# Retention scores of a ViT tower: one product over 128 channels against two over 64 on the two halves of the array's rows

## The chip, the cores and the metric

The kernel runs on one core of one Trainium2 chip, in one launch. The metric is device time in microseconds of that launch; lower is better. A kernel's figure is the median of its runs, and a profile of one execution stands beside it.

## The reference, cut to what matters

The tower has five stages, one after the other: patch tokens, attention, expert-choice layer, retention, top-2 expert layer. The change is in retention. For each of B = 128 images, with S = 65 tokens, D = 128 channels, H = 8 heads of DH = 16 channels, it computes:

```
Q = xpos(einsum('bsd,hde->bhse', X, W_Q), False)
K = xpos(einsum('bsd,hde->bhse', X, W_K), True)
V = einsum('bsd,hde->bhse', X, W_V)
scores = einsum('bhse,bhte->bhst', Q, K)
p = softmax(scores, axis=-1) * Dmat
Y = einsum('bhst,bhte->bhse', p, V)      # then a norm per head
out = (swish(X @ W_G) * Yn) @ W_O
```

All of it is in fp32.

## The kernel before, in words

`retention` (line 852) works through NG = 32 groups of G = 4 images. Each engine has its own program, written out by hand as a list of steps that `ticks` (line 54) turns into a software pipeline: in each tick every step of an engine's list runs once, in the order of the list, for the group that lies as many ticks back as the number beside the step says. So the order of the work on an engine never changes, and a step that waits holds back all that stands behind it in its engine's list. A tick is one group's worth of every step. Steps are tied across engines by semaphores (`wait`, line 72).

PE's list for one tick (its last lines in the function) is: `score(0)`, `make_q`, `turn_p(1)`, `mix(0)`, `turn_y`, `score(1)`, `make_k`, `turn_p(2)`, `mix(1)`, `score(2)`, `make_v`, `turn_p(3)`, `mix(2)`, `out`, `score(3)`, `turn_p(0)`, `mix(3)`, `turn_x`. The number in brackets is the image j in the group.

How the scores are made: queries are kept with channels on partitions, `qt` is [128 channels, 4 x 65]. Keys are spread out into `km`, [128 channels, G, 8 heads, 65]: for each head a block of 65 columns which is zero except in that head's own 16 channels, so one product over all 128 channels gives the scores of one head. ScalarE writes it in `mask_k` (L1071) in pieces of 32 channels; head h has the channels 16h to 16h + 15. `score(j)` (L1157 to L1168) makes two products (L1165): weights are the 65 columns of `qt` of image j, the moving operand is 260 columns of `km` (heads 0 to 3, then heads 4 to 7). They go to `p_s[:, 0]` and `p_s[:, 1]`, which lie in two banks of PSUM; `p_s` exists once. The profile shows each fp32 product of this kernel as two LDWEIGHTS and two MATMUL records, so a `score(j)` has four MATMUL records.

Around it:
- VectorE's `shift(j)` waits for `scored`, takes the maxima (L954, `t_neg`), then subtracts them (L957, `t_lg`) and with that gives `p_s` free for the next `score`. ScalarE takes the exponential (L1095), VectorE sums it (L966), GpSimd multiplies by the decay (L1038), PE transposes (`turn_p`, L1176 and L1177), ScalarE copies (L1103, L1104), and PE multiplies with the values (`mix(j)`: L1189 over 8 rows of the array, L1192 over 128).
- `make_q` (L1139, L1140), `make_k` (L1144, L1145) and `make_v` (L1152, L1153, and L1155 for the gate) are products over 128 channels. In `make_v`, L1152 gives the same 64 tokens twice, to partitions 0 to 63 and 64 to 127 of PSUM, as two products of 64 output rows each, and L1153 a product with 8 output rows.
- `out` (L1207) is the last projection; `turn_x` (L1132) transposes the next group's input and waits for the VectorE step `add` (L1004); ScalarE's `keep_x` (L1062) copies it out once in each tick, and its start marks a tick below. VectorE's `rotate_k` (L936, L937, `t_ks`) frees the banks that `make_v` writes to.

Outside retention no line is touched. Two other stretches are spoken of: the routing of the expert-choice layer (L669 to L688) and its dense layers after it.

Of the kernel before, what the change touches and what calls it, by code (L numbers as in the profile page):

```python
# [25 lines left out]
S = NP + 1  # L26
D = 128
# [10 lines left out]
W = G * S  # L38
# [33 lines left out]
def wait(eng, sem, n):  # L72

    if isinstance(n, int) and n <= 0:
        return
    eng.wait_ge(sem, n)  # L76
# [775 lines left out]
def retention(nc, io, st):  # L852
# [8 lines left out]
    with ExitStack() as ctx:  # L861
# [9 lines left out]
        qt = [m.sb(f"t_qt{i}", [D, W]) for i in range(2)]  # L871
        km = [m.sb(f"t_km{i}", [D, G, NH, S]) for i in range(2)]
# [17 lines left out]
        p_s, p_t, p_vc = m.ps("t_ps", [S, 2, 512]), m.ps("t_pt", [2 * NP, NH // 2 + 1, S]), m.ps("t_pvc", [NH, G, D])  # L890
# [13 lines left out]
        with nc.Block() as block:  # L904
# [219 lines left out]
            def _(pe):  # L1124
# [32 lines left out]
                def score(j):  # L1157
                    def step(g, p, j2):
                        n = g * G + j
                        if j == 0:  # L1160
                            pe.wait_ge(s["q_ready"], g + 1)
                            pe.wait_ge(s["km_ready"], 2 * g + 2)
                        wait(pe, s["shifted"], n)
                        for i in range(2):
                            last = nc.tensor.matmul(p_s[:, i, 0:W], qt[p][:, j * S:(j + 1) * S],  # L1165
                                                    km[p][:, j, i * 4:i * 4 + 4, :].rearrange("p a b -> p (a b)"), start=True, stop=True)
                        last.then_inc(s["scored"], 1)
                    return step  # L1168

# [550 lines left out]
```

## Time and profile before

| | |
|---|---|
| median of 3 runs | 1851.85 us |
| lowest, highest | 1828.7, 1853.7 us |
| profiled execution, its own time | 1851.38 us |
| its span in the profile | 1849.6 us |
| retention's steady part in the span | about 680 to 1280 us |
| busy in the span | PE 88%, VectorE (DVE) 76%, ScalarE (ACT) 53%, GpSimd (POOL) 46% |

How to read it: a row of a timeline gives start and length in us, engine, line, operation, written tile and read tiles, shape, count of records merged, and in brackets the idle time of the engine before it with what ended it. PE is the matrix engine's products, PEld its weight loads. "128\*65" behind MATMUL is rows by columns of the array in use, and after it stands the moving operand. PEclk is the clock granted to TensorE as a share of 2.4 GHz, so 0.50 is 1.2 GHz. Ends of matmuls are modelled; their starts are the better guide.

### The profile page before, as it was taken

How to read it: one execution, taken by the hardware profiler on the slowest of the kernel's cores; microseconds unless marked ns; L12 is line 12 of the kernel's file. 1: busy time of each engine (PE TensorE's matmuls, PEld its weight loads, DVE VectorE, ACT ScalarE, POOL GpSimd, SP SyncE). 2: the span in 40 equal slices, each digit the busy share in tenths (PEclk: the TensorE clock that was granted, in tenths of full speed). 3: DMA queues.
4: the chain of work that ended last, by engine and by line, in shares of the span. 5: the costliest groups of instructions: out<-in, count | busy, mean ns of one | idle time of the engine just before them, and what ended most of it. 6: DMA issues, size and time to landing. Idle time of an engine off the chain costs nothing. (4 is left out here: it accounts for less than half of the span.)

```text
span 1849.6 us, 30402 instructions
## 1 busy us (share of the span) xinstructions
PE 1636.5 (88%) x9734; PEld 1245.7 (67%) x9734; DVE 1414.1 (76%) x2591; ACT 985.9 (53%) x2056; POOL 848.3 (46%) x764
## 2 busy tenths in 40 slices
PE   6999977876989959899998989998586899999999
PEld 5777756765974936566565566566486777777777
DVE  6888868875744868999889898987434687877886
ACT  5766735542323435555555554553111687787876
POOL 0000001114840026777676676776310576766765
PEclk9999989995559979999889898896555899999999
DMA  9898800002430000000000000000100444444442
GB/s 352 333 340 341 332 6 0 0 1 71 110 100 0 1 17 1 1 1 0 0 0 0 0 0 0 0 0 1 46 0 4 110 93 101 95 104 99 94 100 51
DMA packets 68739, 134.30 MB, mean 73 GB/s; under 512 B 26574, under 2 KB 39391, under 8 KB 62376
## 3 DMA queue, kind: packets, MB, share of 16 engines
q1 hardware_dynamic: 68648, 133.15, 24.4%
q8 instruction: 49, 0.80, 0.2%
q14 instruction: 42, 0.34, 0.1%
HBM read 124.31 MB, written 8.82 MB: 72 GB/s over the span
## 5 line engine op out<-in xcount | busy, mean ns | idle before, releaser
L1495 POOL TENSOR_TENSOR n_hsp<-n_hs,n_hsp 128x512 fp32r<-128x512 f32 (+1 forms) x204 | 276.7, 1359 | 144.6 <-ACT n_hsp L1558 138.5
L1514 DVE TENSOR_TENSOR n_hs<-n_ph,n_gate 128x512 f32<-128x512 f32 (+1 forms) x272 | 175.8, 660 | 84.7 <-ACT n_ph L1552 77.2
L1578 PE MATMUL n_ph<-n_xs,n_w 128*128 128x512 f32 (+1 forms) x816 | 232.1, 394 | 7.7 <-DMA n_b<-in_b2m 5.8
L1578 PE MATMUL n_py<-n_hsp,n_w 128*128 128x512 f32 (+1 forms) x816 | 226.3, 386 | 0.3 <-POOL n_hsp L1495 0.2
L1038 POOL TENSOR_TENSOR t_pd<-t_ex,decay 65x512 f32<-65x512 f32 x128 | 191.1, 1493 | 32.6 <-ACT t_ex L1095 32.6
L1552 ACT ACTIVATE n_ph<-n_ph,n_b 128x512 f32<-128x512 f32 (+1 forms) x272 | 174.5, 642 | 52.5 <-PE n_ph L1578 51.8
L1049 POOL TENSOR_TENSOR t_rs<-t_ve,minus_half 65x16 f32<-65x16 f32 x64 | 187.5, 2931 | 26.0 <-DVE t_ve L988 25.8
L404 POOL TENSOR_TENSOR a_pr<-a_ex,a_inv 65x260 f32<-65x260 f32 x32 | 19.7, 615 | 391.6 <-DVE a_inv L387 391.6
L137 DVE TENSOR_TENSOR tok_xl<-tok_x,tok_xh 128x2560 fp32r<-128x2560 f32 (+2 forms) x80 | 171.7, 2179 | 23.9 <-ACT tok_xh L131 23.2
L1578 PEld LDWEIGHTS n_ph<-n_xs,n_w 128*128 128x128 f32 x816 | 149.5, 192 | 49.0 <-DVE n_hs L1514 14.1
L1558 ACT CAST n_hsp<-n_hs 128x512 fp32r<-128x512 f32 (+1 forms) x272 | 162.0, 596 | 25.9 <-DVE n_hs L1514 24.2
L1578 PEld LDWEIGHTS n_py<-n_hsp,n_w 128*128 128x128 f32 x816 | 150.7, 188 | 32.8 <-issue 0.7
L1165 PE MATMUL t_ps<-t_km,t_qt 128*65 128x260 f32 x512 | 154.8, 430 | 12.5 <-DVE t_lg L957 8.1
L131 ACT CAST tok_xh<-tok_x 128x2560 fp32r<-128x2560 f32 x64 | 134.7, 2126 | 45.2 <-PE p_emb L187 41.9
L1103 ACT COPY t_pt<-t_pt 128x260 f32<-128x260 f32 x128 | 47.9, 374 | 207.4 <-PE t_pt L1177 207.4
L185 PE MATMUL p_emb<-tok_xh,tok_w 128*128 128x512 f32 (+1 forms) x304 | 124.4, 409 | 14.5 <-DVE tok_xl L137 14.5
L1071 ACT ACTIVATE t_km<-t_kt,head_mask 32x260 f32<-32x260 f32 x256 | 116.5, 502 | 21.3 <-POOL t_kt L1031 19.7
L954 DVE TENSOR_REDUCE t_neg<-t_ps 65x8 f32<-65x520 f32 x128 | 87.9, 687 | 51.4 <-PE t_ps L1165 51.1
L187 PE MATMUL p_emb<-tok_xh,tok_w 128*128 128x512 f32 (+1 forms) x304 | 119.9, 394 | 0.0
L186 PE MATMUL p_emb<-tok_xl,tok_w 128*128 128x512 f32 (+1 forms) x304 | 119.6, 394 | 0.0
L1520 DVE TENSOR_TENSOR n_hsp<-n_hs,n_hsp 128x512 fp32r<-128x512 f32 (+1 forms) x68 | 113.6, 1671 | 0.5 <-ACT n_hsp L1558 0.5
L1095 ACT ACTIVATE t_ex<-t_lg 65x520 f32<-65x520 f32 x128 | 81.4, 636 | 40.5 <-DVE t_lg L957 38.9
(218 smaller groups left out, 3578.8 us busy)
## 6 DMA issues: line engine op xcount, KB each, us to landing
tok_x<-in_patches SPq DMA_DIRECT2D x48, 1280.0 KB, 5.8
n_gate<-gates_by_expert SPq DMA_DIRECT2D x60, 512.0 KB, 4.9
tok_x<-in_patches SPq DMA_DIRECT2D x16, 768.0 KB, 5.2
weighted_rows<-r_woh SPq DMA_DIRECT2D x16, 260.0 KB, 3.5
selt<-weighted_rows SPq DMA_DIRECT2D x16, 260.0 KB, 3.0
out<-n_ho SPq DMA_DIRECT2D x32, 130.0 KB
n_gate<-gates_by_expert SPq DMA_DIRECT2D x8, 320.0 KB, 5.6
r_idxb<-chosen_rows SPq DMA_DIRECT2D x16, 130.0 KB
```

The source lines that it names most:

```text
L131: last = op(out[:, 0:n, :], *[t[:, 0:n, :] for t in ins])
L137: return nc.vector.tensor_tensor(out, full, high, ALU.subtract)
L185: nc.tensor.matmul(p_emb[g % 2][:], w[0][0:k, c0 + c, :], high, start=c0 + c == 0, stop=False)
L187: last = nc.tensor.matmul(p_emb[g % 2][:], w[1][0:k, c0 + c, :], high, start=False, stop=c0 + c == KC)
L1038: nc.gpsimd.tensor_tensor(pd[j][:].rearrange("p (a b) c -> p a b c", a=2), ex[j][:, :, :, 1:S], decay[:, :, :, 1:S], ALU.mult)
L1049: nc.gpsimd.tensor_tensor(rs[:, c], ve[:, c], st["minus_half"][:, c], ALU.pow).then_inc(s["rs_ready"], 1)
L1165: last = nc.tensor.matmul(p_s[:, i, 0:W], qt[p][:, j * S:(j + 1) * S], km[p][:, j, i * 4:i * 4 + 4, :].rearrange("p a b -> p (a b)"), star ...
L1495: nc.gpsimd.tensor_tensor(hsp[n % HB][1][:, c], hs[n % HS][:, c], hsp[n % HB][0][:, c], ALU.subtract).then_inc(low_by_pool, 1)
L1514: nc.vector.tensor_tensor(hs[n % HS][:, c], p_h[n % 4][:, c], gate[e // 2][:, e % 2, c], ALU.mult).then_inc(scaled, 1)
L1552: nc.scalar.activation(p_h[n % 4][:, c], p_h[n % 4][:, c], ACT.Gelu, bias=b1[:, n % NI:n % NI + 1]).then_inc(gelu_done, 1)
L1558: nc.scalar.copy(hsp[n % HB][0][:, c], hs[n % HS][:, c]).then_inc(high_done, 1)
L1578: ins = nc.tensor.matmul(out, w[i], x[j], start=first and i + j == 0, stop=last and i == 1)
```

## The change

`score(j)` takes, for heads 0 to 3, only channels 0 to 63 of `qt` and `km`, and for heads 4 to 7 only channels 64 to 127. What is left out was zero in `km`. Nothing else changes: the same two products per image in the program, with the same 65 weight columns and 260 moving columns each, over 64 rows of the array in place of 128, the first on rows 0 to 63, the second on rows 64 to 127.

```diff
                         for i in range(2):
-                            last = nc.tensor.matmul(p_s[:, i, 0:W], qt[p][:, j * S:(j + 1) * S],
-                                                    km[p][:, j, i * 4:i * 4 + 4, :].rearrange("p a b -> p (a b)"), start=True, stop=True)
+                            rows = slice(i * D // 2, (i + 1) * D // 2)
+                            last = nc.tensor.matmul(p_s[:, i, 0:W], qt[p][rows, j * S:(j + 1) * S],
+                                                    km[p][rows, j, i * 4:i * 4 + 4, :].rearrange("p a b -> p (a b)"), start=True, stop=True)
                         last.then_inc(s["scored"], 1)
```

## Rows read from the trace of the kernel before

**Rows 1.** The page: busy by engine, and granted clock in 40 slices.
```profile
PE 1636.5 (88%) x9734; PEld 1245.7 (67%) x9734; DVE 1414.1 (76%) x2591; ACT 985.9 (53%) x2056; POOL 848.3 (46%) x764
...
PEclk9999989995559979999889898896555899999999
```

**Rows 2.** Windows: the steady part, then four ticks by the start of L1062.
```profile
core 0: us, PE busy (x) PEld busy (x) DVE busy (x) ACT busy (x) POOL busy (x), PEclk, DMA share, GB/s
680.00:1280.00 600.00, 546.63 (x3875) 358.03 (x3874) 529.69 (x1001) 316.21 (x805) 426.59 (x374) 0.90 0.00 0
1029.89:1052.76 22.87, 21.34 (x125) 13.96 (x125) 17.46 (x34) 9.98 (x27) 13.94 (x12) 0.70 0.00 0
1052.76:1071.31 18.55, 16.62 (x129) 10.84 (x127) 17.51 (x34) 10.30 (x27) 14.02 (x12) 0.99 0.00 0
1071.31:1089.84 18.53, 17.05 (x127) 11.37 (x126) 17.46 (x34) 10.21 (x28) 13.95 (x12) 0.92 0.00 0
1089.84:1108.39 18.55, 16.63 (x129) 10.72 (x127) 17.52 (x34) 10.30 (x28) 14.04 (x12) 1.00 0.00 0
```

**Rows 3.** VectorE's timeline: the fourth scores' wait, tick at 2.4 GHz, then tick with 1.2.
```profile
1060.96 0.41 DVE L937 TENSOR_TENSOR t_ks<-t_pm,sin_k 128x260 f32<-128x260 f32 x1
...
1067.94 0.70 DVE L954 TENSOR_REDUCE t_neg<-t_ps 65x8 f32<-65x520 f32 x1 [0.62 <-PE t_ps L1165]
...
1049.39 0.70 DVE L954 TENSOR_REDUCE t_neg<-t_ps 65x8 f32<-65x520 f32 x1 [2.76 <-PE t_ps L1165]
```

**Rows 4.** PE's timeline at 2.4 GHz: scores, make_v, out, scores, turn_x.
```profile
1056.08 1.09 PE L1165 MATMUL t_ps<-t_km,t_qt 128*65 128x260 f32 x4
...
1061.42 0.44 PE L1152 MATMUL t_pm<-wv,t_xt 128*64 128x128 f32 x4 [0.18 <-DVE t_ks L937]
1061.79 0.38 PE L1153 MATMUL t_pvc<-wv,t_xt 128*8 128x128 f32 x2
1062.11 0.44 PE L1152 MATMUL t_pm<-wv,t_xt 128*64 128x128 f32 x4
...
1065.95 1.07 PE L1207 MATMUL t_pm<-wo,t_u 128*65 128x128 f32 x8
1066.86 1.04 PE L1165 MATMUL t_ps<-t_km,t_qt 128*65 128x260 f32 x4
1067.74 0.41 PE L1176 MATMUL t_pt<-ident,t_pd 65*128 65x65 f32 x4
...
1070.10 0.43 PE L1132 MATMUL t_pm<-ident,t_xn 65*128 65x65 f32 x4 [0.96 <-DVE h L1004]
```

**Rows 5.** PE's timeline at one instant, 1061.50: which products have started.
```profile
1061.42 0.33 PE L1152 MATMUL t_pm<-wv,t_xt 128*64 128x128 f32 x2 [0.18 <-DVE t_ks L937]
```

**Rows 6.** PE's timeline at 1.2 GHz, in the tick from 1029.89.
```profile
1034.85 1.94 PE L1165 MATMUL t_ps<-t_km,t_qt 128*65 128x260 f32 x4
1036.59 1.07 PE L1144 MATMUL t_pm<-t_xt,wk 128*128 128x260 f32 x2
...
1042.42 0.70 PE L1152 MATMUL t_pm<-wv,t_xt 128*64 128x128 f32 x4
```

**Rows 7.** Windows: the long fall, before and in a short one, routing, dense layers.
```profile
1029.90:1043.30 13.40, 13.12 (x57) 8.55 (x56) 10.79 (x22) 5.05 (x14) 6.96 (x7) 0.50 0.00 0
1067.40:1070.80 3.40, 2.44 (x24) 1.77 (x23) 2.83 (x5) 2.30 (x8) 3.40 (x2) 1.00 0.00 0
1070.80:1074.20 3.40, 3.40 (x12) 2.10 (x10) 3.24 (x7) 0.86 (x2) 2.40 (x4) 0.50 0.00 0
463.00:520.00 57.00, 57.00 (x378) 57.00 (x377) 44.38 (x201) 17.96 (x47) 46.12 (x75) 0.50 0.42 108
566.00:600.00 34.00, 34.00 (x81) 15.11 (x80) 14.71 (x20) 13.74 (x20) 0.00 (x0) 1.00 0.00 0
```

**Rows 8.** Lines of PE by shape in the routing, 463 to 520.
```profile
L688 PE MATMUL r_pg<-r_sel,h 65*128 65x128 f32 x144 | 33.5, 428 | 0.0
```

## The prediction

> **What bounds the kernel now.** I read the page first: PE is busy 88% of the span, and its granted clock dips again and again in the slices of retention (the 16th to the 28th) [rows 1]. Then the windows of that stage. Its steady part is 600 us long at a mean granted clock of 0.90, and it is made of ticks of two lengths: three of 18.5 us, and one of 22.87 us at a clock of 0.70 [rows 2]. The four add up to 78.5 us, 19.6 us in the mean, so 600 us hold 30.6 ticks. The third of them, at 0.92, takes no longer than the one at 1.00: 18.53 against 18.55. So at 2.4 GHz PE isn't the bound. VectorE is: it is busy for 17.5 of 18.55 us. The timelines show what is left: one wait of 0.62 us in each such tick, that of the fourth maxima (L954) for the fourth scores [rows 3]. It ends a chain that starts when VectorE has read the rotated keys (L937 ends at 1061.37), and runs on PE without a gap through make_v, out and `score(3)` [rows 3, 4].
>
> In the long tick PE is the bound. From 1029.9 to 1043.3 it has 1.2 GHz and is busy 13.1 of 13.4 us [rows 7], score follows on transposes and make_k follows on score without a gap [rows 6], and VectorE waits, once for 2.76 us [rows 3]. Such a fall costs 22.87 - 18.55 = 4.32 us.
>
> **What sets the clock, as far as rows show.** Ahead of the short fall PE had transposes, small products and an idle time of 0.96 us [rows 4, 7]; the clock came back after 3.4 us in which PE made `score(0)` and make_q over 128 rows without a pause. The long fall, at the same place of the tick but after `score(0)`, met make_q alone and then transposes, and lasted until make_v had begun at 1042.42 [rows 6, 7]. And busy time alone doesn't hold the clock: in the routing PE is busy for all of 57 us, and stays at 0.50 throughout; its costliest product uses 65 of 128 rows [rows 7, 8]. In the dense layers, over 128 rows, PE is as busy and stays at 1.00 [rows 7].
>
> **The change part by part.** No instruction is added or removed; 4 `score` steps per tick change, 128 in all.
>
> (a) Overlap. L1152 shows what fp32 products on two parts of the array do: within 0.08 us two of them have started [rows 5], and four records of 128 columns take 0.44 us where eight of L1207, one after the other, take 1.07 [rows 4]. That is a split by columns; a split by rows has no row here. If the two score products overlap likewise, they need two streams of 260 columns in place of four. Four records take 1.09 us, the last 0.38 of it [the first of rows 4], so three spacings are 0.71: a first one of 0.27 that holds a weight load, and two of 0.22. Afterwards: 0.27 + 0.01 to the last start, 0.22 more until PE goes on.
>
> (b) The switch of the array's division. L1153 starts 0.37 us after L1152, though the two overlapped pairs have only 0.16 + 0.11 us of streams, and L1152 comes back 0.32 us after L1153's start, with 0.11 + 0.11 of streams [rows 4]. So a switch costs 0.10 us. Each score now has one before it and one behind it. By the Trainium skill (TensorEngine Tiling (Array Packing), Key Properties) changing the tiling mode drains the engine; the trace agrees with its 0.10 us. Bounds: 0, where PE waits anyway, to 0.2.
>
> (c) Sum at 2.4 GHz. PE's time for `score(3)` falls from 0.88 (1066.86 to 1067.74) to 0.10 + 0.27 + 0.22 + 0.10 = 0.69 us. VectorE gets the scores after 0.10 + 0.28 + 0.38 = 0.76 instead of 1.04 us: 0.28 us sooner. Of the wait of 0.62 us that goes, 0.34 stays. The tick becomes 18.27 us. The other three scores have VectorE's own work before them and give nothing here. If the switch costs 0 or 0.2, the gain is 0.38 or 0.18.
>
> (d) Sum at 1.2 GHz. A score takes 1.74 us (1034.85 to 1036.59) [rows 6]; afterwards 0.05 + 0.43 + 0.43 + 0.20 = 1.1, so 0.65 to 0.7 less. A long fall covers three scores: 2.0 us less, and its cost goes from 4.32 to 2.3 us.
>
> (e) The clock itself. Scores are now four stretches of dense work over all rows: 4 x 0.88 us of a tick. They become half as long and have 64 rows each. The work that brought the clock back in the short fall (`score(0)` and make_q) loses its first half, and a fall then meets what the long one met. The sparse end of the tick remains: PE finishes `mix(3)` some 0.2 us sooner and VectorE's add comes 0.28 us sooner, so the idle of 0.96 us stays at about 0.9, and its neighbours `score(3)` and `score(0)` are thinner. I take it that the clock falls in every tick, where it fell in every second one, and that it comes back only in make_v, as in the long tick, but later in it: I add 0.8 us (between 0.2 and 1.9; L1152 at 1.2 GHz takes 0.70 where it takes 0.44 [rows 4, 6], and make_v has four such rounds). The tick is then 18.27 + 2.3 + 0.8 = 21.4 us, the stage 30.6 x 21.4 = 655 in place of 600 us. The sum is 1851.4 + 55 = 1906, against the profiled execution's 1851.4, which is 0.5 below the median; I say 1905. Its own range is 1880 to 1930.
>
> By the Trainium skill (TensorE: Matmul & The Clock Gate, Part 3) small-K products on different row groups run concurrently, which speaks for the change; by that alone the sum would be that of the first rival.
>
> **The rivals.**
> First, the clock keeps its pattern. Then each four ticks lose 4 x 0.28 + 2.0 = 3.1 us of 78.5, 24 us in the stage: 1827. For it: ticks and falls are locked to each other in a regular pattern, and the dense work that make_q, make_k, make_v and out give is untouched. Against it: the routing at 1.2 GHz with PE always busy.
>
> Second, on the other side of the sum: the falls vanish or never last. All ticks are 18.27 us, the stage 559: 1810, faster by 2.2%. For it: one fall in two already ends at once, and denser delivery of scores could do that for all. It decides if two products side by side count as more than one over all rows. Against it: nothing fills the idle time ahead of L1132.
>
> Third, the clock stays low for nearly all of the stage, as in the routing. An all-low tick before would be 18.55 + 4.32 x 18.55 / 9.1 = 27.4 us (9.1 us is what the 13.4 us of the fall take at 2.4 GHz); minus 4 x 0.67 it is 24.7, and the stage 756: 2007 as the end, some 1960 if half of the ticks do so. For it: L688. Against it: make_v and out stay as they are, and one of them ended every long fall.
>
> Fourth, the change doesn't do what it says: the two products don't overlap, for want of a second path for a moving operand on other rows. Then a score takes 0.88 + 0.2 us, VectorE gets it 0.1 us later, the tick is 18.65, the stage 3 us longer: 1855 with today's clock, more with lower clock. For it: no split by rows of fp32 in the trace. Against it: L1152.
>
> **How the numbers follow.** Falls in every tick: 0.50. Pattern kept: 0.24. Falls vanish: 0.07. Mostly low: 0.12. No overlap: 0.07. The range goes from 1820, below the kept pattern, to 1960; outside lie the vanished falls and the upper half of mostly low. Below 1815 us is faster by over 2%, above 1889 slower by over 2% (about what a measurement of this kernel can tell from no change): faster 0.11 (falls vanish, and a little of the kept pattern), slower 0.52 (0.40 of the first case and the third rival), same 0.37.
>
> **What would show it.** Right in (a): L1165's rows read 64\*65, two start within 0.02 us, four take about 0.66 us. Right in (b): idle of some 0.1 to 0.2 us marked "issue" at the weight loads before and behind them. Right in (c): ticks at 2.4 GHz of 18.3 us, and L954's wait at 0.3. Right in (e): a mean clock of retention near 0.7, no tick without a fall. The prediction is wrong if the granted clock of the stage is still 0.9 or more, whatever the scores do; and if L1165 takes 1.1 us as before, (a) is wrong and the clock is beside the point.

## The result: slower by 7%, and the profile after

The changed kernel takes 1971.1 us in the median of 4 runs (1965.3 to 1976.0), the kernel before 1840.9 in 4 (1828.7 to 1853.7): a ratio of 1.070, with a 95% interval from 1.064 to 1.077. The profiled execution has a span of 1963.5 us, 113.9 more than before. The runs of the kernel before lie in two groups, near 1830 and near 1851 us; the profiled one, from which the prediction set out, is of the upper group.

The page of the changed kernel, granted clock in 40 slices: retention now fills the slices from the 15th to the 29th, mostly at 6 tenths, against 8 and 9 in [rows 1].

```profile
PEclk9999989985589775768566666656555599999999
```

Its windows: the steady part, then four ticks from one start of L1062 to the next, whose lengths repeat in this order from there to the end of the stage; last, the long low stretch in them.

```profile
700.00:1350.00 650.00, 605.22 (x3481) 366.00 (x3481) 486.25 (x909) 278.29 (x719) 382.97 (x331) 0.64 0.00 0
1001.40:1028.20 26.80, 25.87 (x126) 15.58 (x126) 17.72 (x34) 10.00 (x28) 13.98 (x12) 0.50 0.00 0
1028.20:1055.00 26.80, 25.80 (x126) 15.56 (x126) 17.77 (x34) 10.01 (x28) 14.06 (x12) 0.50 0.00 0
1055.00:1077.10 22.10, 20.62 (x126) 12.69 (x126) 17.55 (x34) 9.92 (x27) 13.96 (x12) 0.69 0.00 0
1077.10:1096.90 19.80, 16.78 (x128) 9.79 (x126) 17.53 (x34) 10.32 (x27) 14.04 (x12) 0.90 0.00 0
...
1000.40:1069.10 68.70, 66.33 (x323) 39.60 (x322) 48.36 (x92) 26.00 (x69) 36.10 (x31) 0.50 0.00 0
```

Four ticks were 78.5 us [rows 2], now 95.5. VectorE's work per tick is the same 17.5 to 17.8 us. Two whole ticks out of four have 1.2 GHz from end to end, which no steady tick of before had.

PE's timeline of the changed kernel at 2.4 GHz: the fourth scores and the transposes behind them; below it a look at the single instant 1072.95.

```profile
1072.92 0.66 PE L1166 MATMUL t_ps<-t_km,t_qt 64*65 64x260 f32 x4
1073.51 0.46 PE L1177 MATMUL t_pt<-ident,t_pd 65*128 65x65 f32 x4
```

```profile
1072.72 0.27 PE L1208 MATMUL t_pm<-wo,t_u 128*65 128x128 f32 x1
1072.92 0.44 PE L1166 MATMUL t_ps<-t_km,t_qt 64*65 64x260 f32 x2
```

At most 0.03 us lie between the starts of the two score products, and all four records take 0.66 us in place of 1.04 [rows 4]. The last record of out (L1208) starts at 1072.72 and streams for 0.11 us (a record of out starts every 0.11 us in [rows 4]); the scores start 0.20 us after it, so 0.09 us are the switch. The Trainium skill says both (TensorE: Matmul & The Clock Gate, Part 3, small-K products on different row groups run side by side; TensorEngine Tiling (Array Packing), Key Properties, a change of tiling mode drains the engine); the trace agrees with 0.66 us and 0.09 us.

PE's timeline at 1.2 GHz, in a tick that has it throughout:

```profile
1033.26 1.13 PE L1166 MATMUL t_ps<-t_km,t_qt 64*65 64x260 f32 x4
1034.32 1.23 PE L1144 MATMUL t_pm<-t_xt,wk 128*128 128x260 f32 x2
...
1039.59 0.69 PE L1152 MATMUL t_pm<-wv,t_xt 128*64 128x128 f32 x4
```

and VectorE's wait for the fourth scores in the tick before it, 0.62 and 2.76 us in [rows 3]:

```profile
1023.67 0.70 DVE L954 TENSOR_REDUCE t_neg<-t_ps 65x8 f32<-65x520 f32 x1 [5.94 <-PE t_ps L1166]
```

A score takes 1.06 us (1033.26 to 1034.32) instead of 1.74 [rows 6]. So at either clock the scores are faster, and the kernel is slower because it spends most of the stage at 1.2 GHz. The clock fell at 1000.40; the make_v at 1039.59, the second one since, passes without ending that, and only the third one does, at 1069.10.

### The profile page after: what moved, and what is told of

The parts are those of the page before. It is cut to its first block and busy times, and to the rows that moved or that the text cites. A ratio compares the mean times of both kernels' runs of the same rounds, so it can differ in the third digit from the quotient of the medians.

```text
span 1963.5 us, 30402 instructions
## 1 busy us (share of the span) xinstructions
PE 1751.6 (89%) x9734; PEld 1286.5 (66%) x9734; DVE 1419.5 (72%) x2591; ACT 982.7 (50%) x2056; POOL 849.6 (43%) x764
## 5 line engine op out<-in xcount | busy, mean ns | idle before, releaser
L1166 PE MATMUL t_ps<-t_km,t_qt 64*65 64x260 f32 x512 | 120.1, 558 | 6.0 <-DVE t_lg L957 4.1
L1193 PEld LDWEIGHTS t_py<-t_vpair,t_pt 128*65 128x65 f32 x1024 | 100.2, 189 | 33.3 <-issue 33.3
L1193 PE MATMUL t_py<-t_vpair,t_pt 128*65 128x32 f32 x1024 | 116.1, 268 | 0.0
```

The costliest lines, as they stand in the source:

```text
L1166: last = nc.tensor.matmul(p_s[:, i, 0:W], qt[p][rows, j * S:(j + 1) * S], km[p][rows, j, i * 4:i * 4 + 4, :].rearrange("p a b -> p (a b)") ...
L1193: last = nc.tensor.matmul(p_y[0:S, c:c + 2 * DH], pt[q][:, i, :], v_pair[p][:, j, i, :], start=False, stop=i == NH // 2 - 1)
```

## The experiments

All times stand against the kernel before, run on the same chips: its medians were 1850.2, 1832.7 and 1848.2 us in the three sets of runs. "Clock" is the granted clock in the windows of the steady part (700 to 1250 us of the span unless said otherwise). By row work I mean how many rows of the array take part in products, times how long. In e1, e2 and e10 the scores of heads 4 to 7 are not computed; those three are experiments only.

**e1: both products on the same half.** Edit to the changed kernel:

```diff
-                            rows = slice(i * D // 2, (i + 1) * D // 2)
+                            rows = slice(0, D // 2)
```

> Both score products of an image use channels 0 to 63, so the scores of heads 4 to 7 are zero; they lie on the same half of the array and can't overlap. PE's time for a score is then that of before plus two switches (about 1.08 us at 2.4 GHz), while the rows in use are those of the changed kernel. Theory A (what the changed kernel lost is work over all rows of the array; time on PE alone doesn't hold the clock): the granted clock of the stage is as low as in the changed kernel, 0.55 to 0.7, and the time 1980 to 2080 us, as slow ticks now also have the long scores. Rival B (PE is finished sooner and pauses more, rows don't matter): PE is as busy as before, the clock is 0.9 and the time 1835 to 1860 us.

Measured: 2089.2 us (ratio 1.138, 1.129 to 1.147), clock 0.59 from 700 to 1450. The clock is where theory A has it; the time is 9 us above its range.

**e7: each pair made twice**, so that a score takes PE as long as in e1, but on both halves at once:

```diff
-                        for i in range(2):
+                        for i in (0, 1, 0, 1):
```

> Each pair of split products is made twice (the same result, written twice), so a score has as many streams side by side as before one after the other: PE's time for it is about 1.1 us with two switches, as in the run with both products on one half (2089 us), but the array works on all rows throughout. Theory A: the clock comes back to 0.85 or more and the time is 1835 to 1880 us. Rival (a split product, or the switches, don't hold the clock however much of them there is): the clock is 0.55 to 0.65 and the time 2040 to 2100 us.

Measured: 1881.1 us (ratio 1.024, 1.016 to 1.032), clock 0.88. The time is 1 us above the expected range. Scores of e1, then of e7, in each at both clocks (1.99 and 2.00 us at 1.2 GHz, 1.09 at 2.4; PE's timelines):

```profile
1401.39 1.99 PE L1166 MATMUL t_ps<-t_km,t_qt 64*65 64x260 f32 x4
...
1410.67 1.09 PE L1166 MATMUL t_ps<-t_km,t_qt 64*65 64x260 f32 x4
```

```profile
1081.53 1.09 PE L1166 MATMUL t_ps<-t_km,t_qt 64*65 64x260 f32 x8
...
1091.20 2.00 PE L1166 MATMUL t_ps<-t_km,t_qt 64*65 64x260 f32 x8
```

A score takes PE the same time in both, with the same switches. The row work of a score differs by a factor of two, and the times by 208 us. Rival B (pauses alone) falls with e1, where PE is busy for 730.8 of 750 us and still gets 0.59; below it the steady part of e7:

```profile
700.00:1450.00 750.00, 730.84 (x3515) 431.82 (x3516) 485.71 (x913) 278.65 (x725) 385.64 (x336) 0.59 0.00 0
```

```profile
700.00:1250.00 550.00, 511.17 (x3859) 320.61 (x3857) 469.42 (x886) 278.37 (x710) 376.52 (x325) 0.88 0.00 0
```

e1 and e7 also differ in their data, as the second product of e1 streams only zeros. That is not what sets the clock here: the kernel before and the changed one multiply the same nonzero numbers and have 0.90 and 0.64, and e7 multiplies them twice and has 0.88.

The Trainium skill (TensorE: Matmul & The Clock Gate, Part 1) lets the clock follow how busy PE has been; busy time as the profile counts it doesn't decide here.

**e2: one product per image over all rows**, on the kernel before; the scores of heads 4 to 7 are left out and VectorE reads those of heads 0 to 3 in their place:

```diff
-                        for i in range(2):
+                        for i in range(1):
...
-        scores = p_s[:, :, 0:W].rearrange("p a (b c) -> p a b c", c=S)
+        scores = bc(p_s[:, 0, 0:W], 1, 2).rearrange("p a (b c) -> p a b c", c=S)
```

> One product per image over all 128 rows (heads 0 to 3), the scores of heads 4 to 7 are left out and VectorE reads those of heads 0 to 3 twice. PE's time for a score is 0.44 us at 2.4 GHz, there is no switch of the array's division and no product over 64 rows; work over rows is half of before, as in the changed kernel. Theory A and rival B: the clock falls as in the changed kernel, 0.6 to 0.75, and the time is 1920 to 1970 us (low ticks are shorter by some 4 x 0.2 us than the changed kernel's). Rival C (the switches or the split itself bring the clock down or cost the time): the clock is 0.9 or more and the time 1805 to 1835 us.

Measured: 1880.0 us (ratio 1.022, 1.013 to 1.030), clock 0.76 from 700 to 1270. Neither range was met: the clock falls with no split of the scores and no switch for them, so halved row work is enough to bring it down (PE is also busy for less time here, which e1 showed not to be needed), but it falls less than in the changed kernel (0.64), which has the same row work.

**e10: e2 and a tiny product over 64 rows behind it** (16 columns of constants, not read), which brings two switches per score:

```diff
+                        last = nc.tensor.matmul(p_s[:, 1, 0:16], qt[p][0:D // 2, j * S:(j + 1) * S], wt["wk1"][0:D // 2, 0:16], start=True, stop=True)
                         last.then_inc(s["scored"], 1)
```

> As the run with one product over 128 rows per image (1880 us; heads 4 to 7 left out, heads 0 to 3 read twice), and behind it one tiny product over 64 rows (16 columns, constants, not read), so that each score brings a switch of the array's division before and behind the tiny product. Row work is practically that of e2. The changed kernel has the same row work and 1971 us. If the switches (0.1 us each at 2.4 GHz, more at 1.2 GHz) are what makes up the difference between the two, this one lies at 1930 to 1975 us with a clock of 0.62 to 0.70. If split products hold the clock less than their rows times their time, it stays at 1880 to 1915 us and 0.72 to 0.77.

Measured: 2039.3 us (ratio 1.107, 1.099 to 1.115), clock 0.55. Neither case was met: the time lies far above the higher range, the clock below it. One score of it at 1.2 GHz, in PE's timeline:

```profile
1105.01 1.07 PE L1165 MATMUL t_ps<-t_km,t_qt 128*65 128x260 f32 x2
1106.02 0.40 PE L1167 MATMUL t_ps<-wk,t_qt 64*65 64x16 f32 x2
1106.35 1.23 PE L1144 MATMUL t_pm<-t_xt,wk 128*128 128x260 f32 x2
```

From 1105.01 to 1106.35 PE spends 1.34 us on it, of which two streams of 0.43 do work, and the clock stays low even more than in the changed kernel (0.64). So what e10 adds to a score, two switches and a product that streams almost nothing, lowers the clock where row work is thin already. In this rival C may be half right, but how much of it is the switches and how much the tiny product's own latency was not told apart. Where row work isn't thin, in e7, the switches do little: 0.88 against 0.90.

**e3 and e4: filling the idle time ahead of turn_x**, on the kernel before, with four more products per tick; over 128 rows (e3) or 32 (e4). They read constants and write to partitions of a PSUM bank that nothing reads:

```diff
...
+                def fill(n, rows=slice(0, D)):
+                    def step(g, p, j2):
+                        for _ in range(n):
+                            nc.tensor.matmul(p_vcf[NP:2 * NP, 0, :], wt["wq1"][rows, 0:NP], wt["wk1"][rows, :], start=True, stop=True)
+                    return step
...
-                    (2, score(3)), (2, turn_p(0)), (3, mix(3)), (0, turn_x)])
+                    (2, score(3)), (2, turn_p(0)), (3, mix(3)), (0, fill(4)), (0, turn_x)])
```

> The kernel before, with four more products per tick over 128 rows (constants, 128 columns, to unused partitions of a PSUM bank) where PE otherwise idles ahead of turn_x. The clock should stay at 0.98 or more in the whole stage under theory A and rival B alike; then all ticks are 18.5 to 18.7 us and the time is 1810 to 1825 us. If the falls come from elsewhere than the sparse end of a tick, the clock stays at 0.9 and the time is 1840 to 1860 us.

> As the run before it, but the four added products use 32 rows in place of 128: PE is busy for as long (0.86 us at 2.4 GHz). Theory A: they hold the clock hardly better than idling; falls stay, clock 0.88 to 0.95, time 1835 to 1860 us. Rival B: the same as the fill over 128 rows, clock 0.98 or more, 1810 to 1825 us.

Measured: e3 1824.5 us (ratio 0.992, 0.988 to 0.996), no fall in the steady part, ticks of 18.55 us; e4 1825.8 us (0.991, 0.987 to 0.995), clock 0.97 with a few short falls. e3 is as expected. e4 is not what theory A expected (1835 to 1860 us, 0.88 to 0.95): it lies 1 us beside what rival B did (up to 1825 us, 0.98). Taken alone e4 speaks for B, which e1 rules out as the whole account. One reading that fits both is that the kernel before lacked so little that work over 32 rows nearly made it up; no run tests it by itself, and row work alone is not shown to be the measure.

**e5, e8, e11 and e9: the same fill in the changed kernel**, at three places:

```diff
-                    (2, score(1)), (1, make_k), (3, turn_p(2)), (3, mix(1)),
-                    (2, score(2)), (1, make_v), (3, turn_p(3)), (3, mix(2)), (5, out),
-                    (2, score(3)), (2, turn_p(0)), (3, mix(3)), (0, turn_x)])
+                    (2, score(1)), (0, fill(2)), (1, make_k), (3, turn_p(2)), (3, mix(1)),
+                    (2, score(2)), (0, fill(2)), (1, make_v), (3, turn_p(3)), (3, mix(2)), (5, out),
+                    (2, score(3)), (2, turn_p(0)), (3, mix(3)), (0, fill(4)), (0, turn_x)])
```

> The changed kernel with eight more products over 128 rows per tick at three places where PE idled: two ahead of make_k, two ahead of make_v, four ahead of turn_x. Theory A: the lost work over all rows is given back, the clock stays at 0.97 or more, and what is left of the change is (c): ticks of 18.3 us in place of 18.55, 1805 to 1822 us, so at most 0.6% below the kernel before with its fill (1824.5 us). If the change costs time of itself, by its switches, the ticks are 18.6 us or more and the time is 1825 us or more.

> The changed kernel with only the four products ahead of turn_x. If the sparse end of the tick is what brings the clock down and the rest of the tick is dense enough, the same as with eight: 1805 to 1822 us. If the thinner scores have made other places sparse too (ahead of make_k, ahead of score(2)), falls remain there: clock 0.75 to 0.95, 1840 to 1900 us. I expect the latter.

> The changed kernel with one added product ahead of make_k, one ahead of make_v and four ahead of turn_x (eight were 1820 us with ticks of 18.40 us). If six still hold the clock, ticks are 18.25 to 18.35 us and the time is 1812 to 1820 us, the best so far. If they don't, single falls return and the time is 1825 to 1850 us.

> The changed kernel with four added products over 128 rows only ahead of make_v, behind score(2). The prediction let make_v end every fall; the changed kernel's trace shows it passing one or two make_v at 1.2 GHz before it does. If that is because the dense stretch around make_v became too thin when score(2) was split, each fall now ends at the first make_v: no low stretch longer than some 17 us, clock of the stage 0.72 to 0.82, 1880 to 1925 us. If what lacks is work elsewhere in the tick, low stretches over 30 us remain and the time is 1930 to 1980 us (the added products take 1.7 us of each slow tick).

| run | products ahead of make_k, make_v, turn_x | median us | ratio (95%) | clock |
|---|---|---|---|---|
| e5 | 2, 2, 4 | 1820.2 | 0.990 (0.986 to 0.994) | 1.00 (700 to 1200) |
| e11 | 1, 1, 4 | 1834.7 | 0.996 (0.992 to 1.000) | 0.96 |
| e8 | 0, 0, 4 | 1860.3 | 1.013 (1.006 to 1.020) | 0.89 |
| e9 | 0, 4, 0 | 1903.8 | 1.032 (1.024 to 1.039) | 0.80 |
| changed | 0, 0, 0 | 1971.1 | 1.070 (1.064 to 1.077) | 0.64 |

More work for PE, and less time. But the place counts too: e8 and e9 add the same four products, and the four ahead of turn_x, where PE idles longest, are worth more than those ahead of make_v (1860.3 against 1903.8 us). e5 and e8 came out as expected, but for the ticks of e5, 18.40 us and not 18.3. e11 fell into its second case: with two products fewer than e5 three falls came back. e9 met its first case: no low stretch lasts over 14.1 us.

**e6: the first image's scores over all rows**, the other three split:

```diff
-                            rows = slice(i * D // 2, (i + 1) * D // 2)
+                            rows = slice(0, D) if j == 0 else slice(i * D // 2, (i + 1) * D // 2)
```

> The changed kernel with the scores of image 0 of each group over all 128 rows as before; images 1 to 3 split. By (e) of the prediction it was score(0) with make_q that ended a fall: then low time falls by more than the quarter of the work that comes back, the clock of the stage rises from 0.64 to 0.8 or more, and the time is 1870 to 1910 us. If the place doesn't matter and only the sum of row work counts, some 1920 to 1945 us.

Measured: 1912.5 us (ratio 1.037, 1.030 to 1.045), clock 0.75. The time lies between the two cases and the clock below the first. Nearly half of the loss goes (1.037 against 1.070) for a quarter of the work. Whether that is the place of `score(0)` or a loss that doesn't grow evenly with the work taken away stays open, as no run gives back another image's scores instead.

## Why the prediction was wrong

The direction was right, and so was what it was put down to, lost clock; how long the clock stays lost was not. The prediction says 1905 us, the kernel takes 1971, and that lies outside the range, which ended at 1960.

(a) and (b) held: 0.66 us for the four records, 0.09 us for a switch, and ahead of the weight loads at 1072.92 stand 0.17 us marked "issue". (d)'s price of a score at 1.2 GHz held too, 1.06 us against 1.1. The fourth rival, no overlap, is gone. But (d) let a long fall cover three scores, and in the kernel before it covers two: `score(0)` of that tick still has 2.4 GHz, and from 1029.9 on there are only those at 1034.85 [rows 6] and 1040.52.

```profile
1028.95 1.06 PE L1165 MATMUL t_ps<-t_km,t_qt 128*65 128x260 f32 x4
...
1040.52 1.97 PE L1165 MATMUL t_ps<-t_km,t_qt 128*65 128x260 f32 x4
```

With two, a fall would cost 4.32 - 2 x 0.67 = 3.0 us in place of 2.3 and the sum would be some 1927, still below 1971.

(c) was half right. e5 shows it with the clock held: VectorE's wait for the fourth scores is 0.34 us, as forecast, but its ticks are 18.40 us and not 18.27. What is late next stands in VectorE's timeline of e5:

```profile
1084.51 0.70 DVE L955 TENSOR_REDUCE t_neg<-t_ps 65x8 f32<-65x520 f32 x1 [0.34 <-PE t_ps L1173]
...
1086.45 0.67 DVE L949 TENSOR_TENSOR t_vcls<-t_pvc,t_own 8x512 f32<-8x512 f32 x1
1087.26 0.43 DVE L943 SCALAR_TENSOR_TENSOR t_swish<-t_th,t_pm 128x260 f32 x1
```

and in ScalarE's:

```profile
1085.95 0.74 ACT L1081 COPY t_vpair<-t_pm 64x256 f32<-64x256 f32 x2 [0.90 <-PE t_py L1200]
1086.72 0.39 ACT L1088 ACTIVATE t_th<-t_pm 128x260 f32<-128x260 f32 x1
```

From L949 to L943 there are 0.81 us where e3 has 0.66 (1110.01 to 1110.67): the gate waits 0.15 us for the tanh, which stands on ScalarE behind a copy that PE's `mix(3)` released. The chain through `mix(3)` gained less than VectorE did. That this is the same chain in each tick was read from one tick. With the clock held, the change is thus worth 0.15 us of 18.55, some 5 us in the kernel. The ticks show it; the times alone don't, as the intervals of the two ratios overlap (e3 1824.5 us, e5 1820.2, in different sets).

(e) is the step that failed. It had the clock fall in every tick and come back in the first make_v, for a cost of 2.3 + 0.8 us a tick. No tick is without low clock, as it said, but in the regular part each four ticks have a short fall of some 4 us and a long one, and the long one ends only in the third make_v after it, 68.7 us later (1000.40 to 1069.10). I had counted that less row work starts more falls, and not that the thinner ticks are also too thin to end one. Added work ends them sooner: with four products ahead of make_v (e9) the longest low stretch is 14.1 us, with four ahead of turn_x (e8) 17.3. So it is not shown that the surroundings of make_v, with `score(2)` halved and two switches added, are what matters. What came is my third rival, given 0.12, in half of its strength: two ticks of four are low throughout.

The third rival's price was also too low: a tick wholly at 1.2 GHz takes 26.8 us, not 24.7. I had scaled 4.32 us up from the front part of the tick, where some of the slower PE is hidden behind VectorE's own work. Behind the start of make_v nothing is hidden: 15.4 us (1039.59 to 1055.00), where the kernel before takes 9.9 at 2.4 GHz (1061.42 to 1071.31).

The first and second rivals (clock kept, or no falls) were wrong in sign for this kernel, as two products side by side over half the rows each count no more than one over all rows for as long: the changed kernel has 0.64 where e2 has 0.76, and e7 needed the pairs twice to come back to 0.88.

The mean tick of the four is 23.9 us instead of 19.6. By the prediction's own 30.6 ticks these 4.25 us would be 130 us. The profiled stage lost less, as its first half had more ticks of about 20 us than the regular pattern has: from the first start of L1062 to the last it takes 699.3 us (664.6 to 1363.9) instead of 583.2 (663.6 to 1246.8), 116 us more, and that is the difference of the spans, 113.9. That the medians also differ by 130 us is chance: some 10 of them come from the median of the kernel before, which lies between its two groups, and 6 from a profiled run at the lower end of the changed kernel's.

## What to carry to other kernels

Where the matrix engine's clock is near its edge, work taken off that engine can cost more than it gives: look first whether the engine is the bound at full clock, and look at how many rows it uses, not only at its busy time, in the sparsest part of the loop. Splitting the array in halves speeds the products up (1.04 us to 0.66 for a score), and halves the row work with it. If a loop shows the clock falling and coming back with its own period, a few products that nobody reads, ahead of the longest pause, are a cheap test and may be the better change, though the changed kernel needed them at other places too: here e3 and e5 both beat the kernel before by about 1%, one without the split and one with it.

## What the runs showed of the hardware that I had not expected

With the same row work, two switches and a tiny product per score took e2 from 1880 to 2039 us and the clock from 0.76 to 0.55. And four products over 32 rows held the clock of the kernel before nearly as well as four over 128 (0.97 and 0.99).
